# Attention: when the maxima are turned, when the last weighted sums run, and which engine weighs three heads

## What was changed

The maxima of heads 0 to 7 of batch n+1 are turned after head 12 instead of 8, those of heads 8 to 15 of batch n after head 2 instead of 0. Both now use one PSUM bank, `pa`, whose other users are the projections and the output projection. The fourth group of sums, `values(n, 3)`, moves from the end of batch n to head 1 of the next. The first group moves from head 5 to 6. The tail's pieces move by two heads, the front's pieces by one or two heads the other way. Early stores of two split parts go ahead of the maxima's rows in the DMA queue. In l2a VectorE weighs heads 3, 8 and 13, GpSimd the other 13.

```diff
-        mTp = [bank[:, 0:S].bitcast(BF16) for bank in (pb, pa)]
+        mTp = pa[:, 0:S].bitcast(BF16)
...
-        weighed = count("weighed", H)
+        DVE_HEADS = (3, 8, 13)
+        POOL_HEADS = [h for h in range(H) if h not in DVE_HEADS]
+        weighed = [count("weighed_p", len(POOL_HEADS)), count("weighed_d", len(DVE_HEADS))]
+        def weigh(e, done, n, h):
+            e.wait_ge(exp_done.sem, exp_done.at(n, h + 1))
+            e.tensor_tensor(prob[:, h % 8, 0:S], prob[:, h % 8, 0:S], alw[:, h, :], ALU.mult)
+            e.tensor_tensor(prob[:, h % 8, S:384], prob[:, h % 8, S:384], alw[:, h, 0:P], ALU.mult).then_inc(done.sem, 1)
...
# DMA queue, body(n)
+                early = (0, 1) if has(n + 2) and not of(n + 2).rope else ()
+                if early:
+                    parts_to_dram(n + 2, n % 2, early)
                 if has(n):
                     maxima_rows(n, n % 2, 1)
                 if has(n + 2):
-                    parts_to_dram(n + 2, n % 2)
+                    parts_to_dram(n + 2, n % 2, range(len(early), 3))
...
# GpSimd, body(n)
-                    if has(n) and of(n).alibi:
-                        weigh(n, h)
-                    if h == 6 and has(n + 3):
+                    if has(n) and of(n).alibi and h in POOL_HEADS:
+                        weigh(pool, weighed[0], n, h)
+                    if h == 4 and has(n + 3):
                         rstds(n + 3)
...
# VectorE, body(n)
-                    if h == 1 and has(n - 1):
+                    if has(n) and of(n).alibi and h in DVE_HEADS:
+                        weigh(dve, weighed[1], n, h)
+                    if h == 3 and has(n - 1):
                         outputs(n - 1)
-                    if h == 6 and has(n - 1):
+                    if h == 8 and has(n - 1):
                         residual(n - 1, (n - 1) // B)
...
-                        if h == 2 and of(n + 2).rope:
+                        if h == 1 and of(n + 2).rope:
                             rest(n + 2, n % 2)
...
+                        if h == 4:
+                            statistics(n + 3)
                         if h == 6:
-                            statistics(n + 3)
-                        if h == 8:
                             normalised(n + 3)
-                        if h == 14 and not of(n + 3).rope:
+                        if h == 13 and not of(n + 3).rope:
                             rest(n + 3, (n + 3) % 2)
...
# ScalarE, body(n)
-                if has(n - 1):
-                    sums(n - 1, 1)
...
-                        if h == 1:
+                        if h == 3:
                             maxima_out(n, n % 2, 1)
-                        if h == 11:
+                        if h == 10:
                             sums(n, 0)
-                    if h == 4 and has(n - 1):
+                    if h == 2 and has(n - 1):
+                        sums(n - 1, 1)
+                    if h == 6 and has(n - 1):
                         outputs(n - 1)
-                    if h == 9 and has(n + 1):
+                    if h == 13 and has(n + 1):
                         maxima_out(n + 1, (n + 1) % 2, 0)
...
-                        if h == 10:
+                        if h == 9:
                             transposed(n + 3)
-                        if h == 12:
+                        if h == 11:
                             projected(n + 3, (n + 3) // B)
-                        if h == (14 if of(n + 3).rope else 12):
+                        if h == (13 if of(n + 3).rope else 11):
                             projected_v(n + 3)
...
# TensorE
 def transposes(n):
-                pe.wait_ge(mT_done.sem, mT_done.at(n - 2, 1))
...
 def maxima(n, j):
                 if j == 0:
-                    pe.wait_ge(v_done.sem, v_done.at(min(n + 1, N - 1)))
-                    pe.wait_ge(onT_done.sem, onT_done.at(n - 2))
-                else:
                     pe.wait_ge(raw_done.sem, raw_done.at(min(n + 2, N - 1)))
                     pe.wait_ge(x_done.sem, x_done.at(n - 2))
+                else:
+                    pe.wait_ge(mT_done.sem, mT_done.at(n, 1))
...
 def values(n, l, q):
-                done = weighed if l.alibi else exp_done
-                pe.wait_ge(done.sem, done.at(n, 4 * q + 4))
+                if l.alibi:
+                    for done, heads in zip(weighed, (POOL_HEADS, DVE_HEADS)):
+                        pe.wait_ge(done.sem, done.at(n, len([h for h in heads if h < 4 * q + 4])))
+                else:
+                    pe.wait_ge(exp_done.sem, exp_done.at(n, 4 * q + 4))
...
# TensorE, body(n)
-                    if h == 0 and has(n):
+                    if h == 1 and has(n - 1):
+                        values(n - 1, of(n - 1), 3)
+                    if h == 2 and has(n):
                         maxima(n, 1)
                     if has(n - 1):
-                        if h == 1:
+                        if h == 3:
                             tail_transposes(n - 1)
-                        if h == 3:
+                        if h == 5:
                             tail_outputs(n - 1)
-                        if h == 5:
+                        if h == 7:
                             tail_projection(n - 1, of(n - 1))
-                    if h == 8 and has(n + 1):
+                    if has(n + 3):
+                        if h == 8:
+                            transposes(n + 3)
+                        if h == 10:
+                            projections(n + 3, (n + 3) % 2, (n + 3) // B)
+                        if h == (12 if of(n + 3).rope else 10):
+                            projection_v(n + 3, (n + 3) % 2, of(n + 3))
+                    if h == 12 and has(n + 1):
                         maxima(n + 1, 0)
-                    if has(n + 3):
-                        if h == 10:
-                            transposes(n + 3)
-                        if h == 11:
-                            projections(n + 3, (n + 3) % 2, (n + 3) // B)
-                        if h == (13 if of(n + 3).rope else 11):
-                            projection_v(n + 3, (n + 3) % 2, of(n + 3))
-                    if h in (5, 9, 13) and has(n):
-                        values(n, of(n), (h - 5) // 4)
-                if has(n):
-                    values(n, of(n), 3)
+                    if h in (6, 9, 13) and has(n):
+                        values(n, of(n), (6, 9, 13).index(h))
```

More of the change, by code:

```diff
@@ L278, in load_mask, with parts_to_dram @@
                 sp.dma_start(mi[k][:, :, :], of(n).full_mask[k][n % B]).then_inc(mask_in[k].sem, 16)
-            def parts_to_dram(n, i):
-                for a, done in enumerate((hi_done, mid_done, lo_done)):
+            def parts_to_dram(n, i, levels=(0, 1, 2)):
+                for a in levels:
+                    done = (hi_done, mid_done, lo_done)[a]
                     sp.wait_ge(done.sem, done.at(n))
@@ L363, in _ @@
         def _(pool):
-            start(pool, [rstd_done, turned, qk_done, lo_done, va_done, *bo_done, weighed, *mask_done])
+            start(pool, [rstd_done, turned, qk_done, lo_done, va_done, *bo_done, weighed[0], *mask_done])
             for l in layers:
@@ L417, in values @@
                     pool.tensor_copy(va[i][:, :, :, 0:DH], vt[:, :, :, :]).then_inc(va_done.sem, 1)
[L419 to L423, removed]
             def first():
@@ L472, in _ @@
         def _(dve):
-            start(dve, [ln_step, rest_done, max_done, mparts_done, on_step, x_done])
+            start(dve, [ln_step, rest_done, max_done, mparts_done, on_step, x_done, weighed[1]])
             for l in layers:
@@ L652, in maxima_out @@
                 act.wait_ge(mT_psum.sem, mT_psum.at(n, j + 1))
-                act.activation(mT[i][j][:, :], mTp[j][0:2 * HH, 0:S], ACT.Copy).then_inc(mT_done.sem, 1)
+                act.activation(mT[i][j][:, :], mTp[0:2 * HH, 0:S], ACT.Copy).then_inc(mT_done.sem, 1)
             def sums(n, q):
@@ L685, in body @@
                         act.activation(prob[:, h % 8, 0:of(n).KC], s2[h % 2][:, 0:of(n).KC], ACT.Exp).then_inc(exp_done.sem, 1)
-                        if h == 1:
+                        if h == 3:
                             maxima_out(n, n % 2, 1)
-                        if h == 11:
+                        if h == 10:
                             sums(n, 0)
-                    if h == 4 and has(n - 1):
+                    if h == 2 and has(n - 1):
+                        sums(n - 1, 1)
+                    if h == 6 and has(n - 1):
                         outputs(n - 1)
-                    if h == 9 and has(n + 1):
+                    if h == 13 and has(n + 1):
                         maxima_out(n + 1, (n + 1) % 2, 0)
                     if has(n + 2) and n + 2 >= 2 and of(n + 2).rope:
-                        if h == 1:
+                        if h == 0:
                             high(n + 2, n % 2, of(n + 2))
@@ L699, in body @@
                     if has(n + 3):
-                        if h == 10:
```

(45 more changed lines are left out.)

## What the kernel has to compute

```python
def _L2_attn_ref(x, w_attn, w_proj, decay_raw):
    ...
    q, k, v = jnp.split(x @ w_attn, 3, axis=-1)          # 16 heads of width 8
    logw = -jnp.log1p(decay[:, None, None] * log1p_dist)
    attn_mask = causal[None, :, :] + logw
    scores = jnp.einsum('bhqd,bhkd->bhqk', q, k) * (1.0 / jnp.sqrt(jnp.float32(D)))
    att = jax.nn.softmax(scores + attn_mask[None], axis=-1)
    y = jnp.einsum('bhqk,bhkd->bhqd', att, v)
    y = y.transpose(0, 2, 1, 3).reshape(B, T, C)
    return y @ w_proj
x = x + _L1_attn_ref(_layernorm(x, axis=-1), ...)        # window, rotary
x = x + _L1_xattn_ref(_layernorm(x, axis=-1), ctx_1024, ...)
...
x = x + _L2_attn_ref(_layernorm(x, axis=-1), ...)
...
x = x + _L3_attn_ref(_layernorm(x, axis=-1), ...)        # causal
x = x + _L3_xattn_ref(_layernorm(x, axis=-1), ctx_1024, ...)
```

## Where the time went without the edit

| | |
|---|---|
| time, median of 3 runs | 2664.9 us (2659.46 to 2666.92) |
| profiled execution, its own time | 2663.03 us |
| its span | 2661.3 us |
| TensorE matmul / weight load | 2178.3 us (82%) / 1529.2 us (57%) |
| VectorE / ScalarE / GpSimd | 1578.3 (59%) / 1220.2 (46%) / 679.9 us (26%) |

### Profiler output for the unedited kernel

How to read it: one execution, slowest core, us unless ns; L and a number is a source line. 1 busy time by engine, 2 the same in 40 slices (tenths; PEclk the granted TensorE clock), 3 DMA queues, 4 the chain that set the end, 5 groups by cost and what they waited for, 6 DMA issues and landing times. The chain is left out here.

```text
span 2661.3 us, 50083 instructions
## 1 busy us (share of the span) xinstructions
PE 2178.3 (82%) x17039; PEld 1529.2 (57%) x17039; DVE 1578.3 (59%) x5464; ACT 1220.2 (46%) x3014; POOL 679.9 (26%) x834
## 2 busy tenths in 40 slices
PE   5858664788885997776899999999977688888898
PEld 3536543576553664554566666666655466655565
DVE  3436633556775444663777777776755566665444
ACT  3424321455666222443566666666633355555222
POOL 2121355332112001787322222232210111231000
PEclk8668877899996998898899999999988899999899
DMA  5010114333330002221000000000001233331000
GB/s 217 0 32 4 44 36 132 88 77 82 88 75 1 1 0 60 66 68 26 3 3 3 1 3 4 1 5 1 1 22 54 52 87 97 99 94 47 1 0 16
DMA packets 77930, 112.71 MB, mean 42 GB/s; under 512 B 12829, under 2 KB 57853, under 8 KB 76189
## 3 DMA queue, kind: packets, MB, share of 16 engines
q1 hardware_dynamic: 75650, 105.55, 14.3%
q0 software_dynamic: 2048, 4.20, 0.6%
HBM read 88.85 MB, written 22.18 MB: 42 GB/s over the span
## 5 line engine op out<-in xcount | busy, mean ns | idle before, releaser
L2725 ACT ACTIVATE l2x_prob<-l2x_prob,l2x_negm 128x256 f32<-128x256 f32 x512 | 254.3, 498 | 206.2 <-DVE l2x_negm L2628 206.1
L2628 DVE CUSTOM_DVE_ANT_0 l2x_prob<-l2x_s,l2x_mb 128x256 f32<-128x256 f32 x512 | 186.1, 419 | 157.0 <-PE l2x_s L2838 153.9
L2494 POOL TENSOR_TENSOR l2x_prob<-l2x_prob,l2x_rz 128x512 f32<-128x512 f32 x128 | 133.6, 1044 | 403.9 <-DVE l2x_rz L2616 403.9
L685 ACT ACTIVATE l3a_prob<-l3a_s 128x384 f32<-128x384 f32 (+1 forms) x256 | 138.5, 548 | 134.8 <-PE l3a_s L762 131.2
L685 ACT ACTIVATE l1a_prob<-l1a_s 128x384 f32<-128x384 f32 (+1 forms) x256 | 136.0, 547 | 116.9 <-PE l1a_s L762 68.3
L2640 DVE TENSOR_SCALAR l2x_probT<-l2x_pt 128x512 f32<-128x512 f32 x256 | 163.9, 681 | 0.8 <-PE l2x_pt L2851 0.8
L2838 PE MATMUL l2x_s<-l2x_qk 64*128 64x256 f32 x1024 | 146.2, 404 | 6.8 <-ACT l2x_qk L2705 4.7
L2862 PE MATMUL l2x_ob<-l2x_probT,l2x_va 128*64 128x256 f32 x1024 | 138.8, 392 | 0.0
L2851 PE MATMUL l2x_pt<-ident,l2x_prob 128*128 128x128 f32 x1024 | 132.8, 273 | 1.6 <-DVE l2x_probT L2640 1.6
L2851 PEld LDWEIGHTS l2x_pt<-ident,l2x_prob 128*128 128x128 f32 x1024 | 119.7, 141 | 15.3 <-issue 2.8
L527 DVE CUSTOM_DVE_ANT_0 turn<-l3a_s,l3a_mb 128x256 f32<-128x256 f32 x256 | 96.1, 421 | 52.1 <-PE l3a_s L772 50.9
(11 more groups left out here) (665 smaller groups left out, 5546.3 us busy)
## 6 DMA issues: line engine op xcount, KB each, us to landing
stack<-qk_parts SPq DMA_DIRECT2D x80, 288.0 KB
stack<-qk_parts SPq DMA_DIRECT2D x240, 96.0 KB
qk_parts<-l1a_parts SPq DMA_DIRECT2D x96, 64.0 KB, 2.0
qk_parts<-l3a_parts SPq DMA_DIRECT2D x96, 64.0 KB, 2.0
stack<-in_zeros SPq DMA_DIRECT2D x4, 896.0 KB
qk_parts<-l2a_parts SPq DMA_DIRECT2D x48, 64.0 KB, 2.0
area_a<-in_L_ffn_W SPq DMA_DIRECT2D x3, 1024.0 KB, 7.2
rows_out<-in_zeros SPq DMA_DIRECT2D x1, 2112.0 KB
```

What stands on the lines that cost most here:

```text
L685: act.activation(prob[:, h % 8, 0:of(n).KC], s2[h % 2][:, 0:of(n).KC], ACT.Exp).then_inc(exp_done.sem, 1)
L2628: m = dve.tensor_tensor_reduce(out=prob[:, k % 4, j, t, :], in0=s1[bank(h)][:, t * S:(t + 1) * S], in1=mb[:, i, :], scale=1.0, scalar=3e38 ...
L2725: m = act.activation(prob[:, k % 4, j, t, :], prob[:, k % 4, j, t, :], ACT.Exp, bias=negm[:, k % 2, j, t:t + 1], scale=-1.0, accum_out=row ...
```

## Forecast, written ahead of the run

The prediction took TensorE to bound the three attention programs, with only about 150 us of its waiting reclaimable. It summed 2665 - 120 (waits removed) + 90 (new waits) = 2635 us, range 2590 to 2685.

## Timing with the edit

Faster: a run takes 2.9% less time than it did.

The changed kernel takes 2589.19 us, median of four runs (2582.27 to 2590.17), against 2665.91 us for the kernel before on the same chips. The ratio is 0.9708, 95% interval 0.9682 to 0.9735: faster by 2.9%, 77 us. The profiled execution took 2582.27 us, with a span of 2580.3 us.

The account below looks back on a forecast made before the run.

Parts of the forecast that it names:

- The direction: Whole kernel: faster by over 0.3% given 0.61, within 0.3% 0.13, slower 0.26.
- 120 us of TensorE's waits removed: Three attention programs: TensorE's waits for VectorE's parts, GpSimd and ScalarE's exponentials go, about 120 us in 40 batches.
- 90 us of new ones: Next batch's start: a new wait of 2 us a batch, plus a little for projections' copies; about 90 us given back.
- the parts: Before each turning of the maxima: TensorE's waits for VectorE's two parts go, counted at about 75 us.
- the wait for GpSimd: Weighted sums of the second program: three of sixteen heads fewer should remove most of TensorE's 31.1 us wait.
- The path: Maxima's rows, heads 0 to 7: after the transposes, exponential, copy, two DMA issues and landing take some 5 us.
- The step that failed: Three attention programs: TensorE is busy 724.5 of 875 us, so only about 150 us of waiting can be reclaimed.
- the sum: Whole kernel: 2665 - 120 + 90 = 2635 us, from waits removed and waits given back.

## Review

### Why the prediction was wrong

The change acts in three attention programs: l1 (layers l1a and l1x), l2a, and l3 (l3a and l3x).

**The direction and the net idle time held.** I forecast 2635 us, within 2590 to 2685, from 120 us of TensorE's waits removed and 90 us of new ones. The measured 2589.2 us lie just below the range. Between the first and the last score of the three programs TensorE's waits for the two parts into which VectorE splits the maxima (83.4 us), for GpSimd (28.8 to 11.3 us) and at ScalarE's exponentials (13.9 us) went, 115 us in all. The size of that term was right, with some luck: for the parts I had counted about 75 us, and of the wait for GpSimd I had expected most to go, where 17.5 us did. Why the wait for the parts went was another matter (below).

**The new waits were put too high.** I set 2 us a batch, 80 us, for the rows of the maxima at the next batch's start, and some 10 us for the projections' copies. They measure 57.2 us (1.4 a batch) and 14.3 us, 71.5 together. The path was told rightly, 4.5 us long where I had said about 5, and TensorE had 3.4 us of work beside it where I had said about 3. With smaller gains and losses elsewhere TensorE's idle time fell by 40.8 us where I had forecast 30.

**The step that failed: that TensorE's waiting is all that a new order can reclaim.** Its busy time fell by 36.1 us at the same work, 47% of the 76.9 us that the three programs lost, and the sum had no term for it. Of the 46 us between the forecast and the measured time these are 36; the idle time makes 11. TensorE ran part of its work at its lower level of 1.2 GHz: behind a wait of 2.04 us for VectorE in l3x, the granted clock of the next 2.5 us was 0.53, and weighted sums that take 1.07 us took 1.94. The rows were there to be read: the table before gave clocks of 0.88 in l2a and 0.95 in l3. That idling sets this off was shown by filling the wait of the old kernel with 400 useless products: 22 us faster, 17 of them in these programs, with the clock up from 0.88 to 0.93 in l2a and 0.96 to 0.99 in l3, and no gain in l1, where it had been 0.99. The Trainium skill, "TensorE: Matmul & The Clock Gate", Part 1, says that the throttled state is the default and that activity releases it; the trace agrees, 0.53 behind the wait and, with TensorE busy all the while, 1.00 in the stretch from 2372.5 us. Not all of the busy time is the clock's: in l1 it fell by 7.8 us of 274.8 while the clock rose by 0.01 only. With only two of VectorE's pieces moved in the old kernel (next paragraph) the clock was 1.00 in l1 and l3 already, at 273.4 and 279.4 us of busy time; the whole change has 267.0 and 275.6 us. So 10.2 of the 22.4 us that the busy time of l1 and l3 lost came at an unchanged clock. The single matmuls last no shorter there (the scores of l1 take 261 ns on the mean in both), so they overlap more; why stays open.

**The main cause is not where I looked: it is where two of VectorE's pieces stood.** I took the wait for VectorE's parts as the price of turning the maxima early. In l1 and l3, which bring 50 of the 77 us, it was one of phase. At head 5 TensorE did a projection and a group of sums while VectorE idled; at head 6 VectorE did the residual and the statistics while TensorE idled at the maxima behind head 8. With only the residual moved to head 8 and the statistics to head 4 in the old kernel, the wait for the parts of heads 0 to 7 fell from 69.6 to 23.8 us and the time to 2610.2 us, 54 us less; l1 and l3 got 46.2 of those 50.2 us. With only the first group of sums moved one head later in the old kernel, beside those pieces, the time was 2618.7 us, 45 us less. And with the wait for the parts put back at its old places in the new kernel it took only 19 us more (22 in the three programs). Turning the maxima later with all else as before was not run, so whether that alone takes the wait away is not shown.

**What the rest of the change is worth.** In l1 and l3 the other moves together bring 4 us over VectorE's two pieces: they take away further waits and give most of it back in the wait for the rows of the maxima. Moving the fourth group of sums into the next batch is a loss there: with them back at the batch's end l1 and l3 were 17.0 us shorter. In l2a it is a gain of 8.3 us, and the three heads that VectorE weighs, put back on GpSimd, cost 8.3 us; VectorE's two pieces alone, in the old kernel, bring 4.1 us there. How the rest of l2a's 26.7 us divides was not settled: its clock rose from 0.88 to 0.97 with all parts together, and was 0.94 with the sums put back and 0.93 with the heads put back.

### What to carry to other kernels

Where an engine waits for another at a fixed point of a pipelined order, look at what the other did just before: if it idled behind the first engine and then did a piece of its own, shift one piece by a head before rearranging the dependence itself. Read the granted clock of each stage beside the waits on TensorE, since a wait can cost again in the work behind it; the old kernel's stages at 0.88 and 0.96 had 28 us more busy time than the new one's at 0.97 and 1.00, though not all of it was the clock's. And try the parts of a large rearrangement stage by stage: one of them was worth 8.3 us in one program and lost 17.0 us in two others.

### What the runs showed of the hardware

Added matmuls made the kernel faster: 400 products of 128x128 by 128x256 in a wait took 22 us off the time (2663.0 to 2641.1 us), and nothing off l1, whose clock was 0.99 already. The new waits for the rows, 1.4 us each on average and 2.3 us at most in l1 and l3, left the granted clock at 1.00 there, while waits at the maxima of 1.7 us on average and 2.0 us at most had gone with 0.96 in l3 before, and such of 1.6 and 1.9 us with 0.99 in l1. What tells these apart was not tried.
